# The last two tiles of a transformer layer: where a pair's products and the next pairs' transposes stand

## What was changed

In the last tile but one (t = 14) all seven products of pair 3 run, one after each chunk from n = 1 on; tile 15 has none. VectorE's mixes, reads and norms, ScalarE's roots and the output stores of pair 3 follow. On SyncE, pair 5's eight transposes are issued at n = 3 and 4 of tile 14, and pair 4's eight behind them at n = 6 and 7; before, pair 5's stood at n = 6 of tile 14 and n = 3 and 6 of tile 15, and pair 4's at n = 0, 2 and 5 of tile 15. Some of VectorE's shifts and mixes for pairs 4 and 5 move from behind tile 15 into it. No product, transpose or load is added or left out.

```diff
--- before.py
+++ after.py
@@ -648,7 +648,9 @@
         def prods_after(t, n):
 
             p = (t - LAGD) // 2
-            if t < LAGD or n % 2 == 0:
+            if t == NT - 2 and n:
+                return [(p, n - 1)]
+            if t < LAGD or n % 2 == 0 or t == NT - 1:
                 return []
             if t % 2 == 0:
                 return [(p, n // 2)]
@@ -969,8 +971,12 @@
                     silu(t, n)
                     if n == 1 and 1 <= t and t + 1 < NT:
                         xquant(t + 1)
-                    if t > LAGD and t % 2 and n in (3, 7):
+                    if t > LAGD and t % 2 and n in (3, 7) and t < NT - 1:
                         root2(t - LAGD - 1 + n // 7)
+                    if (t, n) == (NT - 2, 7):
+                        root2(6)
+                    elif (t, n) == (NT - 1, 1):
+                        root2(7)
                     if n == 7 and t + 2 < NT:
                         root1(t + 2)
                 hquant(t, [0])
@@ -1246,7 +1252,45 @@
                             dunit(DUNIT.index(8 * t + n - late), not late)
                     if n == 1 and t + 2 < NT:
                         opadd(t + 2, 1)
-                    if t >= LAGD and t % 2 == 0:
+                    if t == NT - 2:
+                        if n == 0:
+                            norm2(5)
+                            mix(3, 2)
+                            to_int(3, 1)
+                        elif n == 1:
+                            mix(3, 3)
+                        else:
+                            read(3, n - 2)
+                        if n == 2:
+                            mix(3, 4)
+                        elif n == 3:
+                            to_int(3, 2)
+                        elif n == 4:
+                            mix(3, 6)
+                        elif n == 5:
+                            mix(3, 5)
+                        elif n == 6:
+                            stats2(6)
+                    elif t == NT - 1:
+                        if n == 0:
+                            read(3, 6)
+                            stats2(7)
+                            norm2(6)
+                        elif n == 2:
+                            norm2(7)
+                        elif n == 3:
+                            to_int(4, 0)
+                        elif n == 4:
+                            to_int(4, 3)
+                            mix(4, 2)
+                        elif n == 5:
+                            to_int(5, 0)
+                        elif n == 6:
+                            to_int(4, 1)
+                        elif n == 7:
+                            mix(4, 3)
+                            to_int(5, 3)
+                    elif t >= LAGD and t % 2 == 0:
                         m = n
                         if m == 1:
                             mix(p, 2)
@@ -1283,25 +1327,19 @@
                         xconv(t + 1)
                     if n == 7 and t + 2 < NT:
                         rstd(t + 2)
-                    if n == 7 and t >= LAGD - 1 and t % 2:
+                    if n == 7 and t >= LAGD - 1 and t % 2 and t < NT - 1:
                         to_int(p + 1, 0)
                         to_int(p + 1, 3)
                 hscale(t)
-            to_int(5, 0)
-            to_int(5, 3)
-            mix(4, 2)
-            norm2(7)
+            mix(5, 2)
             read(4, 0)
-            mix(5, 2)
-            to_int(4, 1)
-            mix(4, 3)
+            mix(4, 4)
+            to_int(5, 1)
             read(5, 0)
-            to_int(5, 1)
             mix(5, 3)
             read(4, 1)
-            mix(4, 4)
+            mix(5, 4)
             read(5, 1)
-            mix(5, 4)
             read(4, 2)
             to_int(4, 2)
             mix(4, 6)
@@ -1611,7 +1649,7 @@
                         load_tile(t + 4)
                     if 8 * t + n - 4 in DUNIT[1::2]:
                         store_td(DUNIT.index(8 * t + n - 4) // 2)
-                    if t >= LAGD - 1 and t % 2:
+                    if t >= LAGD - 1 and t % 2 and t < NT - 1:
                         if n == 0:
                             turn_h(p + 1, 0)
                             turn_h(p + 1, 3)
@@ -1622,20 +1660,26 @@
                             turn_h(p + 1, 2)
                         elif n == 6 and t > LAGD:
                             store_out(2 * p)
-                    elif t > LAGD and n == 1:
+                    elif LAGD < t < NT - 1 and n == 1:
                         store_out(2 * p - 1)
-                    if t == NT - 2 and n == 6:
-                        turn_h(5, 0)
-                        turn_h(5, 3)
-                    elif t == NT - 1 and n == 0:
-                        load_yr(5)
-                    elif t == NT - 1 and n == 3:
-                        turn_h(5, 1)
-                    elif t == NT - 1 and n == 6:
-                        turn_h(5, 2)
+                    if t == NT - 2 and n in (3, 4):
+                        for i in ((0, 3), (1, 2))[n - 3]:
+                            turn_h(5, i)
+                    elif t == NT - 2 and n == 6:
+                        for i in (0, 3, 1):
+                            turn_h(4, i)
+                    elif t == NT - 2 and n == 7:
+                        turn_h(4, 2)
+                    elif t == NT - 1:
+                        if n == 0:
+                            load_yr(4)
+                            load_yr(5)
+                        elif n == 2:
+                            store_out(6)
+                        elif n == 4:
+                            store_out(7)
                 if t < NT - 1:
                     store_hq(t, 0)
-            store_out(7)
             turn_h(6, 0)
             for n in range(4):
                 store_hq(NT - 1, n)
```

## What the kernel has to compute

```python
x = _layernorm(x + attention(x, w_qkv, w_out))
gate = silu(bitlinear(x, w_gate))           # 1024 -> 4096
up = bitlinear(x, w_up)                     # 1024 -> 4096
x = _layernorm(x + bitlinear(gate * up, w_down))   # 4096 -> 1024
# bitlinear(x, w) = act_quant(x) @ weight_quant(w).T
```

## Baseline

| what | number |
| --- | --- |
| time, median of 3 runs | 1186.12 us (1186.12 to 1194.04) |
| time of the profiled execution | 1196.5 us |
| span of the profile (core 4, the slowest) | 1194.6 us |
| spans of cores 0 to 7 | 1188.8, 1169.9, 1175.3, 1171.6, 1194.6, 1163.7, 1172.9, 1173.9 us |
| busy share TensorE / VectorE / ScalarE / GpSimd | 91% / 67% / 49% / 19% |
| core 4, 1057 to 1093 us: TensorE busy, granted clock | 17.59 of 36.00 us, 0.89 |
| core 5, 1057 to 1093 us: TensorE busy, granted clock | 33.59 of 36.00 us, 1.00 |
| core 4, 970 to 1160 us: all waits of TensorE | 15.2 + 9.6 + 2.9 + 2.4 us |
| core 4, 1055 to 1195 us: VectorE waits for AQ from DMA | 38.1 us, 3 times |
| one gate/up chunk of 16 matmuls; one product of 16 matmuls | 3.45 us; 3.45 us |

### Profiler output for the unedited kernel

How to read it: one execution, slowest core, us unless ns; L and a number is a source line. 1 busy time by engine, 2 the same in 40 slices (tenths; PEclk the granted TensorE clock), 3 DMA queues, 4 the chain that set the end, 5 groups by cost and what they waited for, 6 DMA issues and landing times.

```text
span 1194.6 us, 22349 instructions; the slowest of 8 cores (1163.7 to 1194.6 us)
## 1 busy us (share of the span) xinstructions
PE 1091.6 (91%) x8688; PEld 502.5 (42%) x8710; DVE 805.4 (67%) x1087; ACT 583.6 (49%) x801; POOL 231.0 (19%) x261
## 2 busy tenths in 40 slices
PE   3998998899899878999999999999999999985698
PEld 1443444444344433444444444444444444432243
DVE  2369887678787534798888656757657657465397
ACT  3336788888798976244444444333333432320000
POOL 3011242123232130435544300000000000010000
PEclk9998999999999999999999999999999999997899
DMA  9999999968999965578785596497495589999991
GB/s 276 317 326 336 292 319 321 322 207 253 323 323 335 332 205 166 164 204 224 204 239 158 158 221 174 135 246 208 126 257 155 139 231 182 234 118 176 133 215 71
DMA packets 169798, 269.58 MB, mean 226 GB/s; under 512 B 108832, under 2 KB 120224, under 8 KB 154336
## 3 DMA queue, kind: packets, MB, share of 16 engines
q1 hardware_dynamic: 156336, 221.62, 68.4%
q0 software_dynamic: 13360, 46.54, 13.9%
HBM read 184.89 MB, written 53.87 MB: 200 GB/s over the span
## 4 chain that ended last, share of the span: by engine, by line
PE 68%; DMA 9%; SPq 9%; ACT 8%; issue 2%; DVE 2%; POOL 1%; DVEq 0%; POOLq 0%; ACTq 0%
PE sc L834 35%; PE av L850 8%; SPq L1572 7%; PE pj L665 7%; ACT E L924 6%; PE pj L783 5%; PE av L758 4%; PE sc L711 4%; PE su L850 4%; DMA ring<-wqk 2%; DMA ring<-wg 2%; DMA ring<-wv 2%; PE su L758 2%; DMA ring<-wu 1%; DVE part L1032 1%
## 5 line engine op out<-in xcount | busy, mean ns | idle before, releaser
L924 ACT ACTIVATE E<-sc 128x1024 bf16<-128x1024 f32 (+1 forms) x288 | 263.9, 979 | 48.2 <-PE sc L711 47.7
L834 PE MATMUL sc<-TG,xqT 128*128 128x512 fp8e4 x1024 | 241.9, 379 | 0.0
L834 PE MATMUL sc<-TU,xqT 128*128 128x512 fp8e4 x1024 | 241.9, 379 | 0.0
L947 ACT ACTIVATE sg<-sc,st 128x512 bf16<-128x512 f32 x128 | 87.7, 685 | 279.4 <-PE sc L834 279.1
L1170 DVE TENSOR_TENSOR h<-sc,sg 128x512 f32<-128x512 f32 x128 | 88.2, 689 | 165.4 <-PE sc L834 140.6
L850 PE MATMUL av<-TS,AQ 128*128 128x512 fp8e4 x608 | 138.7, 384 | 17.6 <-DVE yr L1218 15.2
L665 PE MATMUL pj<-xT,wqk 128*64 128x512 bf16 (+1 forms) x928 | 131.3, 393 | 22.6 <-DVE xT L1008 20.1
L834 PEld LDWEIGHTS sc<-TG,xqT 128*128 128x128 bf16 x1024 | 100.2, 98 | 120.8
L834 PEld LDWEIGHTS sc<-TU,xqT 128*128 128x128 bf16 x1024 | 100.2, 98 | 120.8
L711 PE MATMUL sc<-QK,QK 64*128 64x512 bf16 (+3 forms) x640 | 97.1, 357 | 25.6 <-ACT E L924 20.5
L1032 DVE TENSOR_REDUCE part<-ring 128x1 f32<-128x2048 f32 x48 | 107.7, 2279 | 16.9 <-DMA ring<-wg 13.3
(11 more groups left out here) (102 smaller groups left out, 1115.7 us busy)
## 6 DMA issues: line engine op xcount, KB each, us to landing
TS<-tds POOLq DMA_DIRECT2D x35, 1024.0 KB, 8.9
ring<-wg SPq DMA_DIRECT2D x28, 1024.0 KB, 17.1
ring<-wu SPq DMA_DIRECT2D x28, 1024.0 KB, 13.0
ring<-wd SPq DMA_DIRECT2D x16, 1024.0 KB, 15.0
dstg<-wd SPq DMA_DIRECT2D x16, 1024.0 KB, 7.1
hqs<-hq SPq DMA_DIRECT2D x64, 256.0 KB, 7.4
ring<-wqk SPq DMA_DIRECT2D x8, 1024.0 KB, 14.2
ring<-xu SPq DMA_DIRECT2D x8, 1024.0 KB, 24.4
```

The source lines that it names most:

```text
L834: ins = e.matmul(bank[n % 2], xqT[t % 2][:, kc, :], W[:, n, kc * 512:(kc + 1) * 512], start=(kc == 0), stop=(kc == 7))
L924: on(e.activation(E[s % NE][:, :, a:z], SC[s % 2][:, :, a:z], AF.Exp, bias=-CSTAB, scale=0.125), s_sc, s + 1).then_inc(s_exp, 1)
L947: on(e.activation(sg[n % 2], G[n % 2], AF.Silu, scale=col(t, 19)), s_g, i + 1).then_inc(s_sg, 1)
```

## On the chip

Run time went up by 1.3%.

The changed kernel took 1200.96 and 1203.94 us, against a median of 1188.41 us for the kernel before: a ratio of 1.0129, interval 1.0077 to 1.0182. Two more executions, of 1290 and 1313 us, in which the cores of one die showed a granted clock of 0.86 to 0.90, are left out of the ratio. The two intervals do not meet, so how large the loss is stays open; a gain is not there.

What follows compares the result with a forecast made beforehand. The prediction took the slowest core's end to be bound by transposes queued on SyncE, leaving TensorE idle about 30 us; 7.7 us of queue stand plus 3 us for table loads gave about 11 us off: 1175 us, between 1163 and 1187.

Steps and rivals of the forecast that it cites:

- gain of about 11 us: On cores 0 and 4: 7.7 us from the queue's stand plus 3 us for moved table loads, about 11 us off.
- stall about 5 us: TensorE in tile 14: waits for tables of 5 us or so, hidden on core 4 by 30 us of idle time.
- median landing time of 16.7 us: Tile 14: table loads issued three products ahead have some 17 us to land; such loads took 16.7 us at the median.
- cores 0 and 4 are the slow ones: Cores 0 and 4 gain about 11 us; cores 2, 3, 6 and 7 end 19 to 23 us earlier and have room.
- The 3 us credited: Three table loads move ahead of the last tile, out of the crowded stretch: 3 us, estimated from their place alone.
- The 7.7 us: SyncE's queue stands between four transposes begun at 998.67 and the store at 1020.34; issuing all eight together removes this 7.7 us.
- The other side: Loads and transposes in one stretch slow each other; tile 14 stretches some 20 us, time about 1196 us; over 1% slower: 0.08.
- transposes that queue: SyncE on the slowest core: transposes wait in its queue, four taking 38.67 us to issue; from 1020 the chain runs through it.

## Afterwards

### Why the prediction was wrong

The forecast was 1175 us, a gain of about 11 us. Measured was no gain: 1.3% slower at first, 0.3% slower (interval 0.1% faster to 0.7% slower) when measured again.

The main cause: with seven products in tile 14 the 1 MB table loads come every 6.9 us and meet the transposes there, and on most cores each slows the other to about twice its time. On the cores that wait, tables then land 11 to 21 us after issue at the median, where it had been 7.5 to 13.9 in the two profiles of the kernel before; the late ones pass the 17 us that the products allow, and TensorE waits ahead of the end of tile 15, where it had not waited at all. In the profile of the changed kernel that idle time is 7.3 us in the mean of eight cores (0 to 13.3), and with the lower clock behind it tiles 14 and 15 grew by 8.8 us. Behind tile 15 the idle time fell to 5.0 us in the mean, from 11.8 and 8.4 in the two profiles of the kernel before. So the gain is there, and the collision costs more. Three runs show the collision:

- With the loads of three products of tile 14 cut from 1 MB to 8 KB, the changed kernel took 0.9872 of the time before (interval 0.9810 to 0.9934), with no wait for a table in tile 14; the kernel before with the same cut took 1.0005 (0.9955 to 1.0055).
- With the products early but no transpose of h in tile 14, tables landed in 6.6 to 8.0 us at the median and no core waited for one. The loads are not late by themselves.
- With the products early and only four transposes in tile 14, all eight cores waited, up to 14.0 us, and these four took 25 to 38 us to issue; beside loads at the old pace, eight took 19.5 to 28.9 us.

Point by point:

- The prediction expected TensorE to stall about 5 us in the last tile but one, hidden by idle time on core 4 and by room on other cores. This is the step that failed. It set a median landing time of 16.7 us against a budget of some 17 us. The budget was about right: three products at 6.9 us less one of 3.45 are 17.2. The 16.7 us was read from the wrong loads: it is the median of twelve loads from 970 to 1160 us, and seven of them feed products behind tile 15; the loads for pair 3's products had landed in 7.5 to 14.9 us. At the new pace, beside the transposes, the median was 18.4 us on the core that ended last and 21.2 on another. From the last output projection of attention to the end of tile 15 the cores took 112.4 us before and as much as 128.3 after, 126.8 on the core that ended last: 14.4 us more, 11.7 of them idle, where 5 were expected.
- That cores 0 and 4 are the slow ones and gain, while others have room, failed too. In a second profile of the kernel before, core 4 was the fastest and core 6 the slowest; in the changed kernel cores 0 and 4 were fastest, and in its repeat cores 1 and 3. Which cores suffer changes from execution to execution, so idle time seen on one core is not that core's to keep, and a stall common to six cores reaches the end.
- The 3 us credited for three table loads leaving the crowded stretch ahead of the end did not come. The loads got into the transposes' new stretch instead: on the core that ended last the five issued from 1012 to 1047 us took 17.2 to 22.1 us.
- The 7.7 us for which the queue stood between two groups of transposes were worth nothing by themselves. With pair 5's eight transposes moved alone, the time was 0.9987 of before (interval 0.9951 to 1.0024), since pair 4's were still held in tile 15.
- The gain of about 11 us in all was right in sign and rough size: with the three loads cut, the change gave 1.3% against the same cut in the kernel before, some 15 us of 1190.
- The other side, loads and transposes slowing each other, had the mechanism, at about 1196 us and a chance of 0.08 for a loss of over 1%. Its stretch of some 20 us was near the worst core's 15.9.

The trace before already held a sign of it, which the prediction read as transposes that queue. On cores 0 and 4 four transposes from about 1050 us on took 43.01 and 38.67 us to issue, beside table loads (issued from 1040 to 1060 us) that took 18.5 to 28.3 us; on the other six cores four took 11.31 to 18.72 us beside loads of 7.8 to 14.4. Products were at the old pace there until tile 15 ended, so the pace is not the only thing that brings the slowing on. No run takes loads or transposes out of that stretch alone, so there it stays a reading.

VectorE's shifts of pairs 4 and 5 inside tile 15 look guilty in the trace, since gate/up chunks wait up to 10.66 us behind them, but are not: put back behind the tile, the wait for h went and the time was 1.0071 of before (interval 1.0036 to 1.0106). They only show that the transposes are late.

What stays open is where loads and transposes get in each other's way, and why two cores in eight pass this stretch at full pace. The Trainium skill's page "HBM Reference" (Specifications (TRN2)) says that the two NeuronCores of a domain share its bandwidth. If cores 0 and 1 are such a pair, 2 and 3 the next and so on, which no run shows, the numbers fit that only in part: cores 0 and 1 issued the sixteen transposes in 42.41 and 66.35 us, and in the repeat in 72.47 and 43.56, but cores 6 and 7 were both slow, with 64.07 and 74.76 us.

### What to carry to other kernels

When work is moved together in time, price its transfers at the pace of the new place: a landing time read at another place is not a budget, and a margin of half a microsecond on it is none. If operand loads and DMA transposes have to share a stretch, spread the loads or load them ahead of it (neither was tried here), and look at all cores in several profiles before calling one of them slow. A wait charged to an engine's program order may only be passing on a late transfer, so cut the transfer before moving the instruction.

### What the runs showed of the hardware

- Loads on GpSimd's queue and transposes on SyncE's queue slow each other sharply. Eight transposes beside 1 MB loads every 10.4 us issued in 19.5 us on one core (5; 21.6 to 28.9 on the others), with tables landing in 8.6 us at the median; at a load every 6.9 us, four issued in 38.0 us and tables took 16.0 us (core 0). On two cores of eight in the changed kernel, sixteen transposes beside loads at that pace issued in 42.41 and 42.95 us and tables landed in 7.9 and 8.2 us, so the slowing does not always set in.
- Sixteen transposes of 256 KB (by the code) in 42.41 us are 99 GB/s, loads running beside them. The Trainium skill's page "DMA: Bandwidth & Descriptors" (Latency and other measured facts) gives 261 GB/s for a transpose with a non-contiguous middle dimension; this stretch stayed far below it, on its best cores too.
- TensorE's clock fell after a long wait: on core 7 of the changed kernel the mean granted clock was 0.83 in the stretch 1057 to 1093 us, where it had been 1.00 (2.4 GHz) in the two stretches ahead. Behind the 10.66 us of idle time the next eight matmuls took 3.57 us where eight took 1.89 before it, about what half the clock (1.2 GHz) gives:

```profile
1056.99 1.89 PE L836 MATMUL sc<-TG,xqT 128*128 128x512 fp8e4 x8
1069.54 3.57 PE L836 MATMUL sc<-TU,xqT 128*128 128x512 fp8e4 x8 [10.66 <-DVE h L1176]
```

So a wait costs more than its own length: this core idled 13.3 us in tiles 14 and 15, and they took 15.9 us longer.
